# Another order of TensorE's work within a period of an attention kernel

**Profiler page.** The page is one execution under the profiler, slowest core; times in us unless marked ns, Lnnn a source line. Parts: engine busy times, 40 slices in busy tenths (PEclk is TensorE's granted clock), DMA queues, the critical chain, the costliest instruction groups (busy, mean ns, idle before and its releaser), DMA issues.

```text
span 700.7 us, 12589 instructions
## 1 busy us (share of the span) xinstructions
PE 606.4 (87%) x4188; PEld 291.6 (42%) x4188; DVE 513.0 (73%) x1450; ACT 513.6 (73%) x601; POOL 219.6 (31%) x292
## 2 busy tenths in 40 slices
PE   7859974599898899999999989899898569999997
PEld 7748861233232333333333333323322165665654
DVE  3736657588898899899898998898893345665552
ACT  4838650299898899899899898989899616555553
POOL 5541104022422422422422432422400323344430
PEclk9979995589999999999999999999999979999999
DMA  5758995587697798697797697687743330434201
GB/s 182 238 214 281 339 374 162 131 203 191 178 238 175 184 226 176 180 226 180 180 231 180 172 225 179 177 221 181 176 124 89 131 121 0 110 104 118 61 31 60
DMA packets 80500, 121.74 MB, mean 174 GB/s; under 512 B 21546, under 2 KB 35242, under 8 KB 80435
## 3 DMA queue, kind: packets, MB, share of 16 engines
q10 hardware_dynamic: 34464, 61.49, 35.0%
q1 hardware_dynamic: 45842, 59.41, 29.7%
q0 software_dynamic: 128, 0.03, 0.0%
HBM read 78.39 MB, written 29.88 MB: 155 GB/s over the span
## 4 chain that ended last, share of the span: by engine, by line
PE 39%; ACT 18%; issue 15%; DVE 10%; DMA 8%; ACTq 4%; POOL 3%; SPq 2%; DVEq 0%; POOLq 0%
ACT p_sb L692 10%; PE ps L975 10%; PE ps L1078 6%; PE ps L1042 5%; ACT ps L566 5%; PE ps L1128 4%; PE ps L1134 4%; ACTq L684 4%; PE ps L1053 3%; DVE t_sb L855 3%; PE ps L1065 3%; PE ps L1170 2%; DMA c_in<-in_ctx_dram 2%; DMA q_st<-m_rows_dram 2%; DVE mx L855 2%
## 5 line engine op out<-in xcount | busy, mean ns | idle before, releaser
L855 DVE CUSTOM_DVE_ANT_0 t_sb<-ps,bias_q 128x512 f32<-128x512 f32 x512 | 329.5, 686 | 51.2 <-PE ps L1042 31.6
L692 ACT ACTIVATE p_sb<-ps 128x1024 f32<-128x1024 f32 x256 | 251.2, 1021 | 43.5 <-PE ps L1065 28.2
L1042 PE MATMUL ps<-k_st,q_st 49*128 49x512 f32 x512 | 131.6, 512 | 37.7 <-DVE mx L855 21.6
L566 ACT ACTIVATE ps<-seed_t 128x1024 f32<-128x1024 f32 x128 | 131.7, 1029 | 26.8 <-DVE mx L855 21.8
L1078 PE MATMUL ps<-p_sb,v_all 128*17 128x512 f32 x1024 | 135.4, 601 | 0.7 <-ACT p_sb L692 0.7
L1065 PE MATMUL ps<-q_st,k_st 51*128 51x512 f32 x512 | 109.0, 446 | 23.1 <-ACT ps L566 20.8
L1042 PEld LDWEIGHTS ps<-k_st,q_st 49*128 49x128 f32 x512 | 49.6, 191 | 128.7 <-DVE mx L855 99.7
L1053 PE MATMUL ps<-turn,ident 96*32 96x512 bf16 x1024 | 80.3, 385 | 0.4
L1065 PEld LDWEIGHTS ps<-q_st,k_st 51*128 51x128 f32 x512 | 48.8, 187 | 73.6 <-ACT ps L566 67.8
L490 POOL TENSOR_TENSOR o_turned<-o_turned,o_recip 128x256 f32<-128x256 f32 x32 | 19.9, 622 | 152.1 <-DVE o_recip L873 152.1
L1053 PEld LDWEIGHTS ps<-turn,ident 96*32 96x32 bf16 x1024 | 29.2, 98 | 81.7 <-issue 52.4
(11 more groups left out here) (109 smaller groups left out, 855.7 us busy)
## 6 DMA issues: line engine op xcount, KB each, us to landing
bias_q<-xattn_relative_bias_dram ACTq DMA_DIRECT2D x56, 256.0 KB, 5.2
turn<-parts_t ACTq DMA_DIRECT2D x60, 192.0 KB, 3.7
qk_parts_dram<-even_parts SPq DMA_DIRECT2D x8, 1024.0 KB, 6.4
q_st<-qk_parts_dram SPq DMA_DIRECT2D x64, 128.0 KB, 4.3
values_dram<-o_sb SPq DMA_DIRECT2D x32, 256.0 KB, 3.7
seed_t<-in_bias_turned_dram ACTq DMA_DIRECT2D x30, 256.0 KB, 3.6
k_st<-qk_parts_dram ACTq DMA_DIRECT2D x58, 128.0 KB, 3.7
raw_t<-in_bias_turned_dram ACTq DMA_DIRECT2D x28, 256.0 KB, 4.9
```

Source lines behind the costliest of these rows:

```text
L566: return nc.scalar.activation(dst, src, ACT.Identity)
L692: nc.scalar.activation(p_sb[:, n % RING], ps[:, bank:bank + 2, :], ACT.Exp).then_inc(exp_done, 1)
L855: nc.vector.tensor_tensor_reduce(out=t_sb[:, s, :], in0=ps[:, score_bank(j), :], in1=bias_q[:, h % 2, qt, :], scale=1.0, scalar=LOWEST, op ...
L1042: nc.tensor.matmul(ps[:, score_bank(2 * i + s), :], q_st[at:at + ROWS_S, u, pair, qt * P:(qt + 1) * P], k_st[at:at + ROWS_S, u, pair, :], ...
```

**Old kernel.**

| What | Value |
|---|---|
| time, median of 3 runs | 704.39 us (702.57 to 704.98) |
| the profiled execution's own time | 702.43 us |
| its span | 700.7 us |
| TensorE busy | 606.4 us, 87% |
| VectorE busy | 513.0 us, 73% |
| ScalarE busy | 513.6 us, 73% |
| granted TensorE clock, mean | 0.954; 1.00 from 250 to 490 us |
| 250 to 370 us: TensorE, VectorE, ScalarE busy | 110.09, 108.95, 109.90 of 120 us |
| ScalarE instructions in those 120 us | 111, three a period, so 3.24 us a period |
| seed by ScalarE (L566), one | 1029 ns |
| reading transpose of the values by VectorE (L869), one | 712 ns |

**Task.**

```python
q, k, v = split_heads(LN(x) @ Wq.T + bq), split_heads(ctx @ Wk.T + bk), split_heads(ctx @ Wv.T + bv)
scores = einsum('bhqd,bhkd->bhqk', q, k) / sqrt(16) + relative_bias      # bias [1, 16, 512, 512]
scores = where(mask[:, None, None, :], scores, -inf)
out = einsum('bhqk,bhkd->bhqd', softmax(scores), v)
x = x + tanh(g_xattn) * (merge_heads(out) @ Wo.T + bo)
x = x + tanh(g_ffn) * (gelu(((LN(x) @ U1) @ V1) + b1) @ U2 @ V2 + b2)
```

**Change tried.** The order of TensorE's work within a period. `add_bias` moves from the end of a period to the start of the next, the even unit's turned scores come directly behind it, and `weigh` moves up between the first scores and the odd unit's turned scores. No work is added or left out.

```diff
             for i in range(AHEAD):
                 scores(i)
-            add_bias(0)
             pe.wait_ge(bank_cleared, 1)
             pe.wait_ge(ones_col, 1)
             for w in range(PERIODS):
+                add_bias(2 * w)
+                turned_scores(2 * w)
                 if 2 * w + AHEAD < UNITS:
                     scores(2 * w + AHEAD)
-                turned_scores(2 * w)
+                if w >= LAG:
+                    weigh(w - LAG)
                 turned_scores(2 * w + 1)
                 if 2 * w + AHEAD + 1 < UNITS:
                     scores(2 * w + AHEAD + 1)
-                if w >= LAG:
-                    weigh(w - LAG)
-                if w + 1 < PERIODS:
-                    add_bias(2 * w + 2)
             for w in range(PERIODS - LAG, PERIODS):
                 weigh(w)
```

**Forecast.** Three nearly full engines in a ring bound the kernel; a step of 4 x 3.07 + 0.45 = 12.73 us against 12.96 us gives 7 us over 32 steps, so 697 us, range 684 to 711.

**Outcome.** The kernel now needs 1.4% more time.

| What | Before | After |
|---|---|---|
| time, median | 704.53 us (702.57 to 704.98, 4 runs) | 714.34 us (710.65 to 717.14, 4 runs) |
| ratio to before, 95% interval | | 1.0140 (1.0106 to 1.0175) |
| the profiled execution's own time, span | 702.43, 700.7 us | 717.14, 715.4 us |
| mean granted TensorE clock, profiled execution | 0.954 | 0.945 |
| TensorE, VectorE, ScalarE busy, 250 to 370 us | 110.09, 108.95, 109.90 | 107.65, 104.13, 105.75 |

What follows compares the result with a forecast made beforehand.

Steps and rivals of the forecast that it cites:

- What bounds the kernel: Attention stage: TensorE, VectorE and ScalarE nearly full; VectorE idles 45.3 us, ScalarE 43.5 us, mostly given up to TensorE's order.
- the forecast's loss at the read: Step start: values wait for VectorE to read the old ones, 0.35 us a step on ScalarE's late odd exponential.
- The spacing of the scores: TensorE's two scores a period: first to second from 1.29 to 1.74 us, second to first from 1.86 to 1.29 us.
- The ordinary period: Attention periods without a step's hand-over: ScalarE's 3.07 us of work sets the length, against 3.24 us measured before.
- What is given back: Each step of four periods: 0.35 us for values waiting on VectorE's read, plus 0.1 us on the other transposes.
- The rival: Wait for VectorE's read holds scores and odd turned scores 0.95 us a step: 716 us; chance of slower 0.25.

**Why the prediction was wrong.**

The forecast was 697 us, faster, in 684 to 711 us; 714.34 us were measured, slower by 1.4% and outside the range.

The main cause of the loss: the new order lets TensorE reach the first turned scores of a step sooner, counted from VectorE's transpose of that step's row maxima, while the maxima still need as long to come by way of DRAM. With that transpose alone moved ahead of two of VectorE's tiles the loss is gone: 0.9996 of the time before and not 1.0140.

**What bounds the kernel: held.** The forecast saw three engines in a ring, nearly full, their remainder given up to TensorE's order. With both of VectorE's transposes, of the maxima and of the finished values, moved forward to suit the new order, that order takes 698.79 us beside 705.93 us. The 7 us are the size of the gain that was forecast, but in part by luck: the forecast's loss at the read is gone there, and waits for the maxima that it didn't have remain.

**The spacing of the scores: held, where nothing else is last.** TensorE makes scores twice a period. First to second were put at 1.74 us and measured 1.65 to 1.73; second to first were put at 1.29 us and measured 1.28 at best, 1.63 and 1.69 where the bias waited for an exponential. The 1.74 came near with some luck: its 0.38 us for a group of scores was taken as 1.86 less 0.98 and 0.43, which is 0.45, and with 0.45 the sum is 1.88 us.

**The ordinary period: missed.** It was to be ScalarE's 3.07 us, 12.28 us in a step of four. The shortest step after the change took 12.90 us, and steps without a fallen clock 13.29 us on average, against 13.14 before. Even with both transposes moved forward the shortest took 12.50 us. The bias's wait for exponentials, 11.2 us from 130 to 530 us and 12.9 us with both moved, was not in the forecast; what share of the miss is its own was not tried.

**What is given back: this step failed.** The forecast counted one wait, that of the values for VectorE's read of the step before, and put 0.35 us a step on it. That wait exists and was larger, 17.1 us in 27 steps, 0.63 us each. By itself it wasn't what made the kernel slower: with the read moved forward and the wait gone, the kernel stayed at 1.0144 of before. What the step left out, a term put at nothing, is a second hand-over in the same ring. A step's first turned scores need the row maxima, which leave VectorE by a store to DRAM and return by a load. The store's issue is tied to VectorE's order, and the change brought the turned scores forward against it: the bias no longer follows the values, and the turned scores no longer follow the first scores. The time from transpose to use, 10.2 us before and 9.6 us after (medians of 28 steps; 296.79 to 306.88 and 302.46 to 311.85 are two of them), fell to that of the way through DRAM, 9.6 and 9.5 us, and up to 10.9 us. Turned scores that began just as the maxima landed went from 3 to 16 of 28 steps, and the waits for that load from 2.4 to 26.6 us (PE's own idle time from 0.7 to 7.8 us).

**The main cause, shown.** With VectorE's transpose of the maxima moved one unit forward, and nothing else, those waits fell to 4.0 us and the ratio from 1.0140 to 0.9996. The same move in the old order gives 1.0008, so it mends what the change broke. The move the other way, one unit later in the old order, costs 1.2%, but there only 5.5 us show as waits for the maxima, and 20.1 us as waits for queries, whose loads are issued behind the store; it supports the cause less directly. How waits of this size come to 10 us of the kernel's time is not worked out.

**The clock adds to it.** In the profiled execution TensorE ran at the lower of its two levels, 1.2 and not 2.4 GHz, in five short spells between 160 and 520 us; before there was none. Ahead of two spells it had waited 1.1 and 1.4 us for the maxima; ahead of the other three it was busy 2.02 of 3.4 us, 2.69 of 4.0 us and 3.24 of 4.6 us, with waits for the seed and the read. In a spell the values took 1.84 us for 0.98. The Trainium skill, TensorE: Matmul & The Clock Gate, Part 1, gives the array a full and a half rate and has idle time bring back the half one. The trace agrees in the two rates; here no single wait ahead of a fall was longer than 1.4 us. In this execution the five steps with a spell hold 10.2 of the 13.7 us lost over 28 steps, and the lost clock and the waits in them were not told apart. Over all four executions the spells aren't the main cause: the other three had a mean clock of 0.952 to 0.957, and took 710.65 to 714.72 us, where 27 executions of the kernel before, one with the traces and 26 beside the experiments, had 0.944 to 0.956 and took at most 709.17 us. Where those three lost their time isn't shown, as only the slowest has a trace.

**The rival was near in time for another reason.** The forecast's slower case was 716 us, by a whole 0.95 us a step at the read. The time came out close, the wait named was the wrong one. By TensorE's own idle time the read even looked the larger of the two waits, 17.1 us against 7.8, and only the runs told them apart: removing the read's alone lengthened the one for the maxima from 26.6 to 39.8 us with no gain seen, and once the maxima left earlier the same edit won 1.0%. So the two behave as waits in series.

**The way through DRAM is uneven.** The store of the maxima landed after 1.4 to 4.4 us, and in one step the load took 6.13 us, with four 256 KB loads of the bias, and loads of queries and keys, issued in the 4 us around the store. The Trainium skill, DMA: Bandwidth & Descriptors, Latency and other measured facts, says that a transfer's fixed cost is mostly the round trip to memory and rises with the load on it. What the traces show is the range, and a median of 1.7 us in place of 3.0 when the store left one unit earlier; that the load on memory, by the bias loads for one, is the reason was not tried. The whole way was no shorter by the faster store, 9.5 us in both, as SyncE issues four loads of queries between the store and the load of the maxima and is done with them 3.1 us behind the transpose. The load of the maxima ahead of those of the queries was not tried either.

**What to carry to other kernels.**

When an order of work is changed on one engine of a ring, list every hand-over that crosses from another engine's fixed order, the rare ones too: a transfer once in four periods, needed by the first item that was moved forward, decided this case. Look too at what its queue issues in between: here four loads of queries stand in the middle of the maxima's way. Compare the lead of each with the longest transfer time in the trace and not with the median, since a wait of 2.4 us in all says only that the lead just sufficed. And of two waits in series, removing the first shows nothing until the second is gone: try them together before giving either up.

**What was not expected of the hardware.**

- TensorE's granted clock fell to half (at 326 us) in the midst of a stretch where TensorE was 90% busy (107.65 of the 120 us from 250 on), behind a wait of 1.4 us; ahead of none of the five falls was a wait longer. The steps in which it fell took 15.19 us on average, the others 13.29 us.
- A load of 8 KB took 6.13 us to arrive while loads of the bias, of queries and of keys were in flight. A store of 16 KB took anywhere from 1.4 to 4.4 us, with a median of 3.0 us, and of 1.7 us when it left one unit earlier.
- Moving one transpose of 0.21 us by one unit on VectorE, with no work added, was worth 1.4% under one order and nothing under the other.
